# Router intermediates and a copy of the keys' inverse norms placed in a PSUM bank

**Profiler page.** One profiled execution on the slowest core, in us unless ns is written; L12 is line 12 of the kernel. 1 busy time (PEld: TensorE's weight loads), 2 busy tenths in 40 slices (PEclk: granted clock), 3 DMA queues, 4 the chain that ended last, 5 costly groups with the idle time before them and its releaser, 6 DMA issues.

```text
span 2511.4 us, 27620 instructions
## 1 busy us (share of the span) xinstructions
PE 2006.4 (80%) x8174; PEld 1375.9 (55%) x8174; DVE 1740.5 (69%) x2298; ACT 1106.9 (44%) x2168; POOL 934.6 (37%) x790
## 2 busy tenths in 40 slices
PE   6799999999841699999433579787988889888688
PEld 3466666666521476676311346565656656565566
DVE  2788888888627421210039999999999999999800
ACT  1577878778620222222021335355443544445333
POOL 0000000000000224324217777776767776787600
PEclk8899999999975799999767789898998989899788
DMA  4000000000020023223221222112221222122000
GB/s 141 2 25 13 24 12 24 24 12 23 19 88 0 22 56 99 68 55 65 63 75 51 70 71 74 34 49 72 76 61 32 60 73 74 42 46 61 18 19 9
DMA packets 103608, 119.27 MB, mean 47 GB/s; under 512 B 34903, under 2 KB 93351, under 8 KB 101210
## 3 DMA queue, kind: packets, MB, share of 16 engines
q1 hardware_dynamic: 86534, 101.93, 14.2%
q0 software_dynamic: 11520, 10.85, 2.6%
q10 hardware_dynamic: 5460, 5.41, 0.7%
HBM read 68.60 MB, written 49.52 MB: 47 GB/s over the span
## 4 chain that ended last, share of the span: by engine, by line
DVE 41%; PE 5%; issue 3%; ACT 1%; DMA 1%; SPq 0%; DVEq 0%; POOL 0%; ACTq 0%; POOLq 0%
DVE d_state L2254 9%; DVE d_pk L2244 9%; DVE d_outer L2247 8%; DVE d_mk L2242 8%; PE d_py L1916 2%; DVE d_u L2246 2%; DVE d_mask L2292 1%; DVE d_st L2226 1%; DVE d_pk L2269 1%; PE d_pj L1900 1%; PE d_pj L1818 1%; ACT d_xw L2095 1%; DVE d_pk L2261 0%; DVE d_mask L2295 0%; DMA d_wqkvb<-in_wqkvb 0%
## 5 line engine op out<-in xcount | busy, mean ns | idle before, releaser
L1729 POOL TENSOR_TENSOR d_mq<-d_state,d_qkvb 128x1024 f32<-128x1024 f32 x165 | 389.7, 2362 | 241.3 <-DVE d_state L2254 240.2
L1916 PE MATMUL d_py<-d_wex,d_xt 128*128 128x256 f32 x1344 | 338.1, 402 | 2.4 <-ACT d_xt L2103 2.4
L1916 PEld LDWEIGHTS d_py<-d_wex,d_xt 128*128 128x128 f32 x1344 | 260.6, 201 | 52.8 <-issue 11.9
L2254 DVE TENSOR_TENSOR d_state<-d_state,d_outer 128x1024 f32<-128x1024 f32 x165 | 227.8, 1381 | 5.5
L341 POOL COPY h<-imgs 128x148 f32 (+1 forms) x16 | 6.4, 400 | 601.9 <-DVE xh L907 584.9
L1741 POOL TENSOR_TENSOR d_fold<-d_mq 128x512 f32<-128x512 f32 x165 | 222.4, 1348 | 10.3 <-POOL d_mq L1729 7.7
L2244 DVE TENSOR_REDUCE d_pk<-d_mk 128x64 f32<-128x1088 f32 x165 | 213.6, 1295 | 14.1
L1929 PE MATMUL d_po<-d_fold,d_ident 128*128 128x256 f32 x672 | 173.2, 416 | 62.2 <-POOL d_fold L1741 62.2
L2242 DVE TENSOR_TENSOR d_mk<-d_state,d_pk 128x1024 f32<-128x1024 f32 x165 | 201.2, 1219 | 9.8 <-ACT d_qkvb L2046 5.0
L2247 DVE TENSOR_TENSOR d_outer<-d_u,d_pk 128x1024 f32<-128x1024 f32 x165 | 201.3, 1220 | 5.9 <-DVE d_u L2246 0.2
L1929 PEld LDWEIGHTS d_po<-d_fold,d_ident 128*128 128x128 f32 x672 | 141.7, 213 | 88.9 <-POOL d_fold L1741 46.4
(11 more groups left out here) (282 smaller groups left out, 3791.7 us busy)
## 6 DMA issues: line engine op xcount, KB each, us to landing
proj_rows<-d_pr SPq DMA_DIRECT2D x42, 512.0 KB, 2.6
d_qkvb<-proj_rows SPq DMA_DIRECT2D x56, 384.0 KB, 6.4
e_w<-in_w SPq DMA_DIRECT2D x8, 1028.0 KB
e_w<-in_w SPq DMA_DIRECT2D x8, 1024.0 KB
d_h<-acc_rows SPq DMA_DIRECT2D x42, 128.0 KB
o_rows<-d_o SPq DMA_DIRECT2D x56, 96.0 KB, 2.1
d_otm<-o_rows SPq DMA_DIRECT2D x42, 128.0 KB, 2.2
out_dram<-d_outb ACTq DMA_DIRECT2D x41, 128.0 KB
```

Source lines behind the costliest of these rows:

```text
L1729: V.tensor_tensor(heads(mq[t % 2][:]), heads(S[:]), along_i(D[c.par][:, t, 0:HD]), ALU.mult).then_inc(s_mq, 1)
L1916: last = V.matmul(py[:, 0:C], xt[q % 2][:, n // CT, c, :], wex[:, c, e * C:(e + 1) * C], start=False, stop=q == NQ - 1 and n == 2 * CT - 1)
L2254: V.tensor_tensor(S[:], S[:], ou[:], ALU.subtract).then_inc(s_st, 1)
```

**Timings so far.**

| What | Value |
|---|---|
| time, median of 3 (lowest, highest) | 2511.1 us (2509.8, 2512.16) |
| the profiled execution, its time and span | 2513.22 us, 2511.4 us |
| DVE busy | 1740.5 us (69%) |
| PE busy | 2006.4 us (80%) |
| POOL busy | 934.6 us (37%) |
| POOL state times query, 128x1024, L1729 | 165 times, 2362 ns each |
| POOL fold, 128x512, L1741 | 165 times, 1348 ns each |
| DVE state update, 128x1024, L2254 | 165 times, 1381 ns each |
| DVE share of the chain that ended last | 41% of the span (PE 5%) |

**Reference program.**

```python
# delta rule: 16 heads of 16 x 16 state, 165 steps one after the other
k = k / jnp.maximum(jnp.linalg.norm(k, axis=-1, keepdims=True), NORM_EPS)
def step(S, inp):
    q_t, k_t, v_t, beta_t = inp
    retrieval = jnp.einsum('bhij,bhj->bhi', S, k_t)
    S = S + jnp.einsum('bhi,bhj->bhij', beta_t * (v_t - retrieval), k_t)
    o_t = jnp.einsum('bhij,bhj->bhi', S, q_t)
    return (S, o_t)
...
# router of the last layer: 8 experts, one is chosen
logits = jnp.einsum('bsd,ed->bse', x, router_w) + router_b
probs = jax.nn.softmax(logits, axis=-1)
weights = jnp.max(probs, axis=-1)
top1 = jnp.argmax(probs, axis=-1)
```

**Patch.** Five small tiles (the maximum `mx`, the sum `sm`, its reciprocal `rc`, the rank maximum `mr`, and the "equals the maximum" mask, now a tile `top` of its own) move from SBUF to free columns of `pk`. The inverse norms are still made by ScalarE in SBUF (`inv`); DVE now copies them to `invp` in `pk`, and the scaling of the keys reads the copy. The copy adds one semaphore wait of DVE on itself to each chunk. Nothing else differs.

```diff
+        P0 = CH * HD + HD + CH * HH
+        invp, mx, sm, rc, mr, top = (pk[:, a:b] for a, b in itertools.pairwise(
+            itertools.accumulate((CH * HH, NT3, NT3, NT3, NT3, NT3 * E8), initial=P0)))
+        top = top.rearrange("p (i e) -> p i e", e=E8)
...
             def keys_end(k):
                 dve.wait_ge(s_inv, k.of(1, 1))
+                l_kb.then(V.tensor_copy(invp, inv[:]))
                 kk = D[k.par][:, :, HD:2 * HD].rearrange("p t (h j) -> p t h j", h=HH)
-                V.tensor_tensor(kn..., kk, inv[:]..., ALU.mult).then_inc(s_kn, 1)
+                V.tensor_tensor(kn..., kk, invp..., ALU.mult).then_inc(s_kn, 1)
...
             def router_a(k):
-                l_rt.then(V.tensor_reduce(mx[:], lgt[:], AX.X, ALU.max))
-                V.tensor_tensor(lgs[:], lgt[:], over8(mx[:]), ALU.subtract).then_inc(s_ls, 1)
+                l_rt.then(V.tensor_reduce(mx, lgt[:], AX.X, ALU.max))
+                V.tensor_tensor(lgs[:], lgt[:], over8(mx), ALU.subtract).then_inc(s_ls, 1)
...
             def router_b(k):
-                l_rt.then(V.tensor_reduce(sm[:], ex[:], AX.X, ALU.add))
-                l_rt.then(V.reciprocal(rc[:], sm[:]))
+                l_rt.then(V.tensor_reduce(sm, ex[:], AX.X, ALU.add))
+                l_rt.then(V.reciprocal(rc, sm))
                 dve.wait_ge(s_ls, k.of(1, 1))
-                l_rt.then(V.tensor_scalar(mask[:], lgs[:], 0.0, None, ALU.is_equal))
-                l_rt.then(V.tensor_tensor(mask[:], mask[:], rev[:]..., ALU.mult))
-                l_rt.then(V.tensor_reduce(mr[:], mask[:], AX.X, ALU.max))
-                l_rt.then(V.tensor_tensor(mask[:], mask[:], over8(mr[:]), ALU.is_equal))
+                l_rt.then(V.tensor_scalar(top, lgs[:], 0.0, None, ALU.is_equal))
+                l_rt.then(V.tensor_tensor(mask[:], top, rev[:]..., ALU.mult))
+                l_rt.then(V.tensor_reduce(mr, mask[:], AX.X, ALU.max))
+                l_rt.then(V.tensor_tensor(mask[:], mask[:], over8(mr), ALU.is_equal))
...
-                V.tensor_tensor(wm[:], mask[:], over8(rc[:]), ALU.mult).then_inc(s_wm, 1)
+                V.tensor_tensor(wm[:], mask[:], over8(rc), ALU.mult).then_inc(s_wm, 1)
```

More of the change, by code:

```diff
@@ L5 @@
+import itertools
 import numpy as np
@@ L1510, in phase_delta @@
         dtile = [sb(f"dt{i}", [128, CT, 128]) for i in range(NT3)]
-        mx, lgs, ex, sm, rc = sb("mx", [128, NT3]), sb("lgs", [128, NT3, E8]), sb("ex", [128, NT3, E8]), sb("sm", [128, NT3]), sb("rc", [128, NT3])
-        mask, mr, wm = sb("mask", [128, NT3, E8]), sb("mr", [128, NT3]), sb("wm", [128, NT3, E8])
+        lgs, ex, mask, wm = (sb(n, [128, NT3, E8]) for n in ("lgs", "ex", "mask", "wm"))
         xt = [sb(f"xt{n}", [128, 2, CT, 128]) for n in range(2)]
@@ L2219, in end @@
                     assert self.n == self.per, (self.n, self.per)
-            l_st1, l_st3, l_step, l_rt, l_kb = Link(s_l1, 1), Link(s_l3, 1), Link(s_lstep, 3 * CH), Link(s_lrt, 7), Link(s_lkb, 1)
+            l_st1, l_st3, l_step, l_rt, l_kb = Link(s_l1, 1), Link(s_l3, 1), Link(s_lstep, 3 * CH), Link(s_lrt, 7), Link(s_lkb, 2)
             def stats(k, x, st, mv, link, done):
@@ L2262, in keys_sums @@
                 V.tensor_scalar(ss[:], ks, 1e-12, None, ALU.max).then_inc(s_ss, 1)
-                l_kb.end()
             @stage
@@ L2267, in keys_end @@
                 dve.wait_ge(s_inv, k.of(1, 1))
+                l_kb.then(V.tensor_copy(invp, inv[:]))
                 kk = D[k.par][:, :, HD:2 * HD].rearrange("p t (h j) -> p t h j", h=HH)
-                V.tensor_tensor(kn.rearrange("p t (h j) -> p t h j", h=HH), kk, inv[:].rearrange("p (t h) -> p t h", h=HH).unsqueeze(3).broadcast_to([128, CH, HH, DH]), ALU.mult).then_inc(s_kn, 1)
+                V.tensor_tensor(kn.rearrange("p t (h j) -> p t h j", h=HH), kk, invp.rearrange("p (t h) -> p t h", h=HH).unsqueeze(3).broadcast_to([128, CH, HH, DH]), ALU.mult).then_inc(s_kn, 1)
+                l_kb.end()
             @stage
@@ L2288, in router_b @@
                 dve.wait_ge(s_ex, k.of(1, 1))
-                l_rt.then(V.tensor_reduce(sm[:], ex[:], AX.X, ALU.add))
-                l_rt.then(V.reciprocal(rc[:], sm[:]))
+                l_rt.then(V.tensor_reduce(sm, ex[:], AX.X, ALU.add))
+                l_rt.then(V.reciprocal(rc, sm))
                 dve.wait_ge(s_ls, k.of(1, 1))
-                l_rt.then(V.tensor_scalar(mask[:], lgs[:], 0.0, None, ALU.is_equal))
-                l_rt.then(V.tensor_tensor(mask[:], mask[:], rev[:].unsqueeze(1).broadcast_to([128, NT3, E8]), ALU.mult))
-                l_rt.then(V.tensor_reduce(mr[:], mask[:], AX.X, ALU.max))
-                l_rt.then(V.tensor_tensor(mask[:], mask[:], over8(mr[:]), ALU.is_equal))
+                l_rt.then(V.tensor_scalar(top, lgs[:], 0.0, None, ALU.is_equal))
+                l_rt.then(V.tensor_tensor(mask[:], top, rev[:].unsqueeze(1).broadcast_to([128, NT3, E8]), ALU.mult))
+                l_rt.then(V.tensor_reduce(mr, mask[:], AX.X, ALU.max))
+                l_rt.then(V.tensor_tensor(mask[:], mask[:], over8(mr), ALU.is_equal))
                 wait(dve, s_xw, k.of(NT3, 0))
                 wait(dve, s_wt, k.of(1, 0))
-                V.tensor_tensor(wm[:], mask[:], over8(rc[:]), ALU.mult).then_inc(s_wm, 1)
+                V.tensor_tensor(wm[:], mask[:], over8(rc), ALU.mult).then_inc(s_wm, 1)
                 l_rt.end()
```

**Outcome.** Faster: a run takes 2.5% less time than it did.

The changed kernel takes 2446.73 us (four runs, 2443.17 to 2450.58) against 2510.55 us for the kernel before (also four runs; the median of the first three was 2511.1). The ratio is 0.9745, 95% interval [0.9728, 0.9762], which is 64 us less. Its profiled execution has a span of 2445.8 us against 2511.4 us; VectorE (DVE) is busy for 1675.4 us against 1740.5 us, 65.1 us less. All that VectorE saved shows in the span.

What follows compares the result with a forecast made beforehand. It took VectorE to bound the third phase: 69 us of excess removed, less 3.5 us for the copy, net 65 us, less 2 us for state updates, gave 2448 us, range 2438 to 2472.

Steps and rivals of the forecast that it cites:

- VectorE sets the pace: Third phase: VectorE is busy 80.65 us of an 85 us stretch, against 72.91 for TensorE and 61.67 for GpSimd.
- Which instructions wait: Third phase: four small VectorE instructions, 866 to 1986 ns each, wait until GpSimd lets go of something shared in SBUF.
- The one for the wait: The long VectorE instructions have all inputs in SBUF and follow a state update, which starts GpSimd's 2.36 us product.
- The one for the cure: With an input or the output in PSUM, each of the four VectorE instructions was expected to lose its excess.
- The sum over the groups: Over 14 chunks: subtraction 27.8 to 2.6, first mask 25.6 to 2.6, last mask 12.1 to 2.6, scaling 23.9 to 13 us.
- The 2 us taken off for state updates meeting GpSimd elsewhere: State updates on VectorE now meet GpSimd at other moments, which takes 2 us off the gain.
- The milder miss: Router's first mask still waits because its only input stays in SBUF: 23 us stay, time about 2470 us.
- The strongest way to the slower side: Denser work pulls TensorE's granted clock from 0.92 to about 0.77; its chunk work overfills the old pitch, about 2520 us.

**Why the prediction was right, and where its steps stood.**

**The main cause.** The kernel became faster by 64 us (2510.55 to 2446.73) because four small VectorE instructions of each chunk no longer wait for GpSimd: the router's subtraction of the maximum, its first mask and its last mask, and the scaling of the keys. All four had every input in SBUF and came while GpSimd worked from SBUF, on the 2.36 us product of state and query that each state update releases, or on the fold behind it. The three of the router ended with the GpSimd operation (the first mask at 1708.69 us, the product at 1708.67 us, and so in 12 of 14 chunks), the longer scaling 0.81 us behind it. With one input in PSUM, or for the first mask its output, they took 179, 186, 178 and 962 ns. The test of the cause moved nothing to PSUM: with GpSimd's two step operations cut to 64 elements the same instructions fell from 1986, 1830, 866 and 1704 ns to 250, 178, 182 and 943 ns, and the kernel took 2418.5 us. With that cut the change itself brought no gain: 2425.2 us with it against 2418.5 us without, and 1.7 us more between the first and the last state update.

The Trainium skill, page "SBUF — State Buffer", section "Who interferes with whom", describes an exclusive lock on ports that VectorE and GpSimd share, taken by a VectorE instruction with two SBUF inputs against a GpSimd instruction that reads SBUF, and by copies and tensor-scalar operations in a two-port mode. The trace agrees for the three with two SBUF inputs, of which the scaling waited (1704 ns) though its output was in PSUM. The first mask has one SBUF input and an SBUF output, and moving only its output to PSUM freed it (1830 to 186 ns). The Trainium skill, page "VectorE: DVE Perf Modes", section "What auto-detection actually checks", asks for a single source and the destination in SBUF for the two-port mode 2×_2P, which fits that move; which mode the mask ran in no trace here shows.

**VectorE sets the pace.** This held. It was busy for 80.65 of 85 us before and for 80.27 after, and the 65.1 us that it saved in busy time appear as 65.6 us of the span.

**Which instructions wait.** The prediction read the excess as a wait until GpSimd lets go of something shared in SBUF, and that held. It gave two conditions. The one for the wait, all inputs in SBUF behind a state update, left out that the multiplication by the ranks meets it between the two masks (both inputs in SBUF) and takes 183 ns: that one starts in the 0.18 us gap between GpSimd's product and fold, so the other engine's moment decides too, and the last mask waited for the fold. The one for the cure, an input or the output in PSUM, was too wide: the scaling had its output in PSUM all along and took 1704 ns, and only its input in PSUM made it 962. It made no difference here, because the change moves an input wherever there are two.

**The sum over the groups.** The prediction added up the four excesses over 14 chunks, 69 us, and took off 3.5 us for the copy of the inverse norms. Measured by the groups' totals: subtraction 27.8 to 2.5, first mask 25.6 to 2.6, last mask 12.1 to 2.5, scaling 23.9 to 13.5, copy 2.7. That is 25.3 + 23.0 + 9.6 + 10.4 - 2.7 = 65.6 us. The scaling's estimate (0.93 us) was low by 0.03 us and the copy's (0.25 us) high by 0.06 us.

**The 2 us taken off for state updates meeting GpSimd elsewhere.** Nothing of the kind came: their total was 227.8 us before and 228.1 after. This term was too large by about 2 us, more than the 1.3 us between 2448 and 2446.7, which the spread of the runs (2443 to 2451) would cover as well.

**The milder miss: the first mask might still wait, since its only input stays in SBUF, at about 2470 us.** It didn't. It takes 186 ns with its output in PSUM. A wait there would have been as dear as feared: with that output alone back in SBUF the changed kernel took 2471.9 us.

**The strongest way to the slower side: the denser work pulls TensorE's clock down to 0.77, at about 2520 us.** It didn't. The mean granted clock was 0.893 before and 0.904 after; in the same 85 us stretch it was 0.92 in both, with TensorE busy for 72.91 and then 74.84 us. TensorE did its work in the shorter time. The 2520 us came with no sum: by the clock alone, 72.91 us at 0.92 would be 87.1 us at 0.77, 2.1 us over the 85; carried over the 1067.8 us of the steps that is 26 us over the kernel before, an estimate of 2537.

**What the sum took for granted.** It added the groups' excesses as if each were a debt of its own instruction. Those of the two masks are not: they belong to one run of instructions that meets GpSimd's product and fold. With the first mask alone in PSUM the kernel took 2503.5 us, 7 us less than before: of its 23.0 us the last mask and the weighting behind it (the mask times the reciprocal of the sum) took 14.2 us over, because they now reached the product and the fold while these still ran. Had the change been only that tile, the same sum would have forecast 23 us and 7 would have come. With the same tile taken back to SBUF in the changed kernel, 25 us were lost and the wait stood in one instruction, at 1816 ns. The sum came out right here because in the changed kernel each router instruction with two inputs has one of them in PSUM and the first mask its output, so that none is left to inherit the wait. With only the copy and the scaling of the keys changed the kernel took 2505.1 us, 6 us less, near the 7.7 us of their groups; the instruction behind the scaling, the step's first product, already reads PSUM.

**What to carry to other kernels.**

When a tiny VectorE instruction takes a microsecond or more, lay GpSimd's timeline beside VectorE's: if both end together, size it by the GpSimd operation and not by its elements. One input in PSUM, even by a copy of 48 elements at 192 ns, took such instructions with two inputs out of the conflict; an output in PSUM was enough for the one with a single input, and not for the scaling with two. Only a run of instructions that is freed to its end gives the whole wait back; free one alone and the next one can inherit it. Before summing such excesses, write the new start of each later instruction against the other engine's timeline.

**What the runs showed of the hardware that was not expected.**

- An output in PSUM did not spare an instruction with two SBUF inputs: the scaling of the keys, written to PSUM in every kernel, took 1704 ns beside GpSimd's full work, 943 with GpSimd's step work cut, 962 with one input in PSUM.
- A small gap is enough. Between GpSimd's product and its fold lie 0.18 us, and the multiplication by the ranks, both inputs in SBUF, started there and ran in 182 to 184 ns in each of the 12 chunks in which the masks around it took 2.1 and 0.98 us.
- Not every instruction with SBUF on both sides waits. The sum and the reciprocal, one input each, ran at 0.18 us in the middle of GpSimd's product, where the first mask, also with one input, waited 2.1 us.
- It seems to work both ways. In the changed kernel GpSimd scales 6 elements a partition in 1.24 us (L1699, 1751.78 to 1753.02) while the state update runs from 1751.68 to 1752.90. The group averages 1076 ns; in the kernel before with GpSimd's step work cut, 13 of its 14 run beside VectorE instructions that have an input in PSUM and take some 0.26 us. The other, ahead of all updates, starts inside a 1.49 us VectorE operation on two SBUF inputs (1255.49 to 1256.98) and takes 1.36 us, to 1257.10. No run moved that operation alone.
- The state updates hold another 24.8 us of excess, which the change does not touch: 227.8 us with GpSimd's full work, 203.0 us with its step work cut.
- Instructions that reduce into PSUM or invert there are a little dearer than in SBUF: 186 against 178 ns for the sums, 190 against 176 ns for the reciprocal.
